# Expert weights per slot tile copied by VectorE into rings, a changed order of ranking, and lots of four and four batches

## The diff under test

VectorE copies both up and down weights of each slot tile into rings of four buffers, with the expert numbers of a body loaded together at its start. The DMAs of up weights on the queues of SyncE and ScalarE and the register load on TensorE are gone. The lots are 4 and 4 batches (5 and 5 bodies), 9 instead of 12 tiles are scattered inside the LRU stage, and in layer 0 the second lot is ranked before the first rows are turned.

```diff
--- before.py
+++ after.py
@@ -26,7 +26,7 @@
 F1 = 4
 H, DH = 16, 8
 HG = 4
-GROUPS = (3, 5)
+GROUPS = (4, 4)
 NG = len(GROUPS)
 FIRST = [sum(GROUPS[:g]) for g in range(NG)]
 GS = [-(-(2 * TB * n + E - 1) // 8) * 8 for n in GROUPS]
@@ -391,7 +391,7 @@
                                     in_=s.XN[:, j, :], in_offset=None).then_inc(s.scattered[g], 16)
 
 
-TURN_TILES, FRONT_TILES = 3, 12
+TURN_TILES, FRONT_TILES = 3, 9
 
 
 def lru_block(nc, s, A, sem, sb):
@@ -952,7 +952,8 @@
     scattered, stored = s.scattered, sems("stored", 2)
     sums = s.sums = Sums(sem, layer)
 
-    x_load, w_load, loaded = s.x_load, s.w_load, 16 * BODIES * layer
+    x_load, loaded = s.x_load, 16 * BODIES * layer
+    up_ready, down_ready = sem("up_ready" + tag), sem("down_ready" + tag)
     (x_turned, xT_ready, hid_ready, gelu_done, y_ready, yb_ready) = (
         sem(n + tag) for n in ("x_turned", "xT_ready", "hid_ready", "gelu_done", "y_ready", "yb_ready"))
     x_done = None
@@ -969,18 +970,22 @@
     W2 = (s.w2T if layer == 0 else s.down)[:, :, :].rearrange("p (e c) d -> p e (c d)", c=NC)
     xrows = [x.rearrange("(n p) d -> p n d", p=P) for x in s.xslots]
     yrows = [y.rearrange("(n p) d -> p n d", p=P) for y in s.yslots]
-    xt, xT, wst, hb, yb, YG = s.xt, s.xT, s.wst, s.hb, s.yb, s.YG
+    xt, xT, hb, yb, YG = s.xt, s.xT, s.hb, s.yb, s.YG
+    up, down = s.wst[0:RING], s.wst[RING:2 * RING]
     flat = lambda t: t.rearrange("p j d -> p (j d)")
 
 
-    def expert(eng, i, t):
-
-        return eng.value_load(s.te[0:1, bass.ds(BT * i + t, 1)], min_val=0, max_val=E - 1)
+    def numbers(eng, first, count):
+
+        _, values = nc.values_load_multi_w_load_instructions(
+            s.te[0:1, bass.ds(first, count)], engines=[eng.engine], min_val=0, max_val=E - 1,
+            skip_runtime_bounds_check_because="place() writes min(count of ends, E - 1), which lies in 0 to E - 1")
+        return values
 
     with nc.Block() as block:
         @block.sync
         def _(sp):
-            def loads(g, n, start=False):
+            def loads(g, n):
 
 
                 i = n + BODY0[g]
@@ -988,14 +993,6 @@
 
                     wait_apart(sp, x_turned, 2 * i + (r + 1))
                     sp.dma_start(xt[r][:, :, :], xrows[g][:, bass.ds(BT * n + TB * r, TB), :]).then_inc(x_load[r], 16)
-                    for t in range(TB * r, TB * r + TB):
-                        if layer == 0 and t % 2 and not start:
-                            continue
-
-                        wait_apart(sp, hid_ready, BT * i + (t + 1))
-                        e = expert(sp, i, t)
-                        sp.dma_start(wst[t][:, :], W1[:, bass.ds(e, 1), :].rearrange("p e f -> p (e f)"))\
-                          .then_inc(w_load[t], 16)
 
             def stores(g, n):
 
@@ -1007,7 +1004,7 @@
             for g in range(NG):
 
                 sp.wait_ge(scattered[g], 16 * 2 * TB * GROUPS[g] * (layer + 1))
-                loads(g, 0, start=g == 0)
+                loads(g, 0)
                 if g > 0:
                     stores(g - 1, GB[g - 1] - 1)
                 with sp.Fori(0, GB[g] - 1) as n:
@@ -1057,11 +1054,11 @@
                 act.activation(s.top[:, 1, :], s.top[:, 1, :], ACT.Exp).then_inc(exp_ready, 1)
                 warm(act, s, 0, ACT.Gelu)
 
-            def body(i, more):
+            def body(i):
+                if layer == 1:
+                    of_tile = numbers(act, BT * i, BT)
                 for t in range(BT):
-                    if layer == 1:
-                        e = expert(act, i, t)
-                    act.wait_ge(hid_ready, BT * i + (t + 1 + BT))
+                    act.wait_ge(hid_ready, BT * i + (t + 1 + RING))
 
                     act.wait_ge(y_ready, BT * i + (t + 1))
                     if layer == 0:
@@ -1069,21 +1066,13 @@
                     else:
                         for c in range(NC):
                             m = act.activation(hb[t % RING][:, c * P:c * P + P], psH[t % RING][:, c * P:c * P + P], ACT.Gelu,
-                                               bias=s.upb[:, bass.ds(e * NC + c, 1)])
+                                               bias=s.upb[:, bass.ds(of_tile[t] * NC + c, 1)])
                     m.then_inc(gelu_done, 1)
-                    if layer == 0 and t % 2 and more:
-
-                        e = expert(act, i + 1, t)
-                        act.dma_start(wst[t][:, :], W1[:, bass.ds(e, 1), :].rearrange("p e f -> p (e f)")).then_inc(w_load[t], 16)
-
-            for start, end in ((0, GB[0] - 1), (GB[0] - 1, BODIES - 1)):
-                if layer == 0 and start:
-
-                    act.wait_ge(s.placed, NG)
-                with act.Fori(start, end) as i:
-                    warm(act, s, i + (BODIES + B - 2 if layer else 1), ACT.Gelu)
-                    body(i, True)
-            body(BODIES - 1, False)
+
+            with act.Fori(0, BODIES - 1) as i:
+                warm(act, s, i + (BODIES + B - 2 if layer else 1), ACT.Gelu)
+                body(i)
+            body(BODIES - 1)
             if layer == 1:
                 for b in range(GD, B):
                     shared(b)
@@ -1114,14 +1103,46 @@
                     dve.wait_ge(stored[r], 16 * i)
                 dve.tensor_copy(flat(yb[r][:, :, :]), psY[r]).then_inc(yb_ready, 1)
 
+            def copy_up(i, t, e):
+
+                dve.wait_ge(hid_ready, BT * i + (t + 1))
+                dve.tensor_copy(up[t % RING][:, :], W1[:, bass.ds(e, 1), :].rearrange("p e f -> p (e f)")).then_inc(up_ready, 1)
+
+            def copy_down(i, t, e):
+
+                dve.wait_ge(y_ready, BT * i + (t + 1))
+                dve.tensor_copy(down[t % RING][:, :], W2[:, bass.ds(e, 1), :].rearrange("p e f -> p (e f)")).then_inc(down_ready, 1)
+
+            UPS = RING + 2
+
             def body(i, more):
-                outputs(i, 0)
-                if more:
-                    turned(i + 1, 0)
-                    turned(i + 1, 1)
-                outputs(i, 1)
+
+                of_tile = numbers(dve, BT * i + RING, BT + 2 if more else RING)
+                for t in range(BT):
+                    if t == TB - 1 and more:
+                        turned(i + 1, 0)
+                    if t == BT - 2 and more:
+                        turned(i + 1, 1)
+                    if t + UPS < BT or more:
+                        copy_up(i, t + UPS, of_tile[t + UPS - RING])
+                    if t + RING < BT or more:
+                        copy_down(i, t + RING, of_tile[t])
+                    if t % TB == TB - 1:
+                        outputs(i, t // TB)
+
+            def first_weights():
+                of_tile = numbers(dve, 0, UPS)
+                for t in range(RING):
+                    copy_up(0, t, of_tile[t])
+                for t in range(RING):
+                    copy_down(0, t, of_tile[t])
+                for r in two:
+                    turned(0, r)
+                for t in range(RING, UPS):
+                    copy_up(0, t, of_tile[t])
 
             if layer == 1:
+                dve.wait_ge(s.w1_in, 32)
                 for b in range(GD):
                     gates(b)
                     shared(b)
@@ -1130,11 +1151,10 @@
                 top_of(dve, s, link, 1, 0)
                 top_of(dve, s, link, 1, 1)
                 dve.tensor_tensor(s.top[:, 1, :], s.top[:, 1, :], s.top[:, 0, :], ALU.subtract).then_inc(exp_in, 1)
-            for r in two:
-                turned(0, r)
-            if layer == 0:
                 read_rank(dve, s, 1, bank(7))
                 place(dve, s, link, 1)
+            first_weights()
+            if layer == 0:
                 dve.wait_ge(exp_ready, 1)
                 dve.wait_ge(s.placed, NG)
                 link(dve.tensor_scalar(s.gt[:, :], s.top[:, 1, :], 1.0, None, ALU.add))
@@ -1163,7 +1183,7 @@
             if layer == 1:
                 pe.wait_ge(s.w1_in, 32)
             pe.sem_inc(x_turned, 2)
-            pe.sem_inc(hid_ready, BT)
+            pe.sem_inc(hid_ready, RING)
             pe.sem_inc(y_ready, RING)
 
             def gates(b):
@@ -1210,26 +1230,26 @@
 
             def first(i, t):
                 r = t // TB
-                pe.wait_ge(w_load[t], 16 * i + (loaded + 16))
+                pe.wait_ge(up_ready, BT * i + (t + 1))
                 if t % TB == 0:
                     pe.wait_ge(xT_ready, 2 * i + (r + 1))
 
                 pe.wait_ge(gelu_done, BT * i + (t + 1))
                 for c in range(NC):
-                    m = pe.matmul(psH[t % RING][:, c * P:c * P + P], wst[t][:, c * P:c * P + P],
+                    m = pe.matmul(psH[t % RING][:, c * P:c * P + P], up[t % RING][:, c * P:c * P + P],
                                   xT[r][:, (t % TB) * P:(t % TB) * P + P], start=True, stop=True)
                 m.then_inc(hid_ready, 1)
 
             def second(i, t):
                 r = t // TB
-                e = expert(pe, i, t)
+                pe.wait_ge(down_ready, BT * i + (t + 1))
```

(7 more changed lines are left out.)

## The computation

```
logits = tokens @ router_w.T                      # layer 0, 128 -> 256 -> 128
topv, topi = jax.lax.top_k(logits, 2)
for e in range(8):
    h = jax.nn.gelu(tokens @ w1[e].T, approximate=False)
    out = out + gate[:, e:e + 1] * (h @ w2[e].T)
...
up = jnp.einsum('th,ehi->tei', xf, up_w) + up_b   # layer 1, 128 -> 512 -> 128
hact = jax.nn.gelu(up, approximate=False)
eo = jnp.einsum('tei,eih->teh', hact, down_w) + down_b
shared = (gelu(xf @ sw_up + sb_up) @ sw_down + sb_down) * 0.1
out = shared + combined                            # then divided by its row maximum
```

## The kernel as it stood

| | kernel before |
|---|---|
| median time (lowest, highest) | 1024.76 us (1019.99, 1027.22) |
| profiled execution, its span | 1024.64 us, 1022.9 us |
| TensorE busy | 836.2 us, 82% |
| VectorE busy | 550.4 us, 54% |
| ScalarE busy | 479.2 us, 47% |
| GpSimd busy | 412.4 us, 40% |
| weight loads of the layer 0 down matmuls: idle before them with nothing seen that they waited for | 23.4 us |
| one scatter on GpSimd, from start to start (64 in each layer) | 1.26 us |

### Profiler output for the unedited kernel

The page is one execution under the profiler, slowest core; times in us unless marked ns, Lnnn a source line. Parts: engine busy times, 40 slices in busy tenths (PEclk is TensorE's granted clock), DMA queues, the critical chain, the costliest instruction groups (busy, mean ns, idle before and its releaser), DMA issues. The chain is left out here.

```text
span 1022.9 us, 20501 instructions
## 1 busy us (share of the span) xinstructions
PE 836.2 (82%) x5585; PEld 611.7 (60%) x5586; DVE 550.4 (54%) x1204; ACT 479.2 (47%) x1001; POOL 412.4 (40%) x520
## 2 busy tenths in 40 slices
PE   2798748288825989999999999995728999999995
PEld 2576547276712555655556565553616999999764
DVE  4579452022563798777777777763661111134265
ACT  3375522022211456677676766664312455555420
POOL 3564817635017831323323232221147740700374
PEclk9999959789966899999999999997559999999996
DMA  5920137357505322121221312100003666765222
GB/s 162 362 60 13 42 116 217 96 172 203 169 21 156 121 58 86 39 93 40 98 76 50 102 34 94 47 1 1 1 26 109 221 231 209 243 204 196 75 70 62
DMA packets 105197, 111.94 MB, mean 109 GB/s; under 512 B 12416, under 2 KB 74558, under 8 KB 105150
## 3 DMA queue, kind: packets, MB, share of 16 engines
q1 hardware_dynamic: 90978, 89.43, 27.3%
q0 software_dynamic: 8192, 16.79, 5.8%
q10 hardware_dynamic: 5980, 5.14, 1.6%
HBM read 41.06 MB, written 38.80 MB: 78 GB/s over the span
## 5 line engine op out<-in xcount | busy, mean ns | idle before, releaser
L1574 ACT ACTIVATE Pb<-ps,low 128x512 f32<-128x512 f32 x320 | 216.3, 688 | 137.5 <-PE ps L1673 88.2
L902 POOL DMA_INDIRECT YG<-yslots,slot x128 | 126.9, 991 | 149.8 <-DMA yslots<-yb 112.1
L1452 DVE TENSOR_REDUCE m<-ps 128x4 f32<-128x1024 f32 x128 | 156.2, 1221 | 54.7 <-PE ps L1650 35.7
L1673 PE MATMUL ps<-Q,KZ 128*128 128x128 f32 (+3 forms) x512 | 173.7, 400 | 4.7 <-ACT Pb L1574 4.0
L390 POOL DMA_INDIRECT xslots<-XN,slot x128 | 123.4, 964 | 86.3 <-DVE slot L381 46.4
L1376 POOL TENSOR_SCALAR_AFFINE_SELECT Pb<-Pb 128x512 f32<-128x512 f32 (+1 forms) x84 | 67.6, 804 | 191.4 <-ACT Pb L1574 190.8
L1673 PEld LDWEIGHTS ps<-Q,KZ 128*128 128x128 f32 x512 | 93.3, 192 | 82.1 <-ACT Pb L1574 55.8
L1219 PE MATMUL ps<-xT,wst 128*128 128x128 f32 x960 | 137.4, 281 | 1.4 <-DVE rk L344 0.9
L1650 PE MATMUL ps<-KZ,Q 128*128 128x512 f32 x320 | 118.4, 449 | 12.9 <-DMA KZ<-terms 8.6
L1071 ACT ACTIVATE hb<-ps,upb 128x128 f32<-128x128 f32 x320 | 91.3, 368 | 74.4 <-PE ps L1219 73.0
L1219 PEld LDWEIGHTS ps<-xT,wst 128*128 128x128 f32 x960 | 123.2, 197 | 3.2 <-issue 2.0
(11 more groups left out here) (254 smaller groups left out, 1203.9 us busy)
## 6 DMA issues: line engine op xcount, KB each, us to landing
wst<-up SPq DMA_DIRECT2D x80, 256.0 KB
xt<-xslots SPq DMA_DIRECT2D x40, 256.0 KB
yslots<-yb SPq DMA_DIRECT2D x40, 256.0 KB, 2.4
terms<-high SPq DMA_DIRECT2D x32, 256.0 KB, 2.2
Q<-terms SPq DMA_DIRECT2D x128, 48.0 KB
KZ<-terms SPq DMA_DIRECT2D x128, 48.0 KB
wst<-w1T SPq DMA_DIRECT2D x44, 128.0 KB
wst<-w1T ACTq DMA_DIRECT2D x36, 128.0 KB
```

The lines of the kernel that those rows point to most:

```text
L902: pool.indirect_dma_start(out=s.YG[:, TB * w + j, k, :], out_offset=None, in_=s.yslots[group][:, :], in_offset=bass.IndirectOffsetOnAxis(a ...
L1452: w = dve.tensor_reduce(top[:, :, (TB + 1, 3, TB, None, 1)[u]], ps.rearrange("p (t g k) -> p g t k", t=2, g=HG), AX.XY, ALU.max)
L1574: act.activation(Pb[:, NCH * (gg % 2) + c, :], bank(4 + c % 2), ACT.Exp, bias=s.low[:, :], scale=DH ** -0.5)\
L1673: w = pe.matmul(ps[:, col:col + T - kt * P], KZ[:, HG * gg + g, kt * P:kt * P + P], Q2[gg % 2][:, kt * P:T], start=True, stop=not masked)
```

## On the chip

Change in run time: -1.2%.

The changed kernel takes 1009.58 us (median of 20 runs, 1005.23 to 1018.96) against 1021.59 us for the kernel before in the same comparison (20 runs, 1018.66 to 1027.22). The ratio is 0.9882, 95% interval 0.9867 to 0.9896: 12 us faster. The two profiled executions took 1009.49 and 1024.64 us, with spans of 1007.5 and 1022.9 us.

What follows compares the result with a forecast made beforehand. Layer 0 was taken as bound by TensorE's work plus waits for rows and expert-number loads, layer 1 by TensorE (99% busy). About -21 us in layer 0 and +12 in layer 1 net -9: 1015 us, range 1001 to 1029.

Steps and rivals of the forecast that it cites:

- Layer 0, the length of a body: Layer 0: a body of eight slot tiles goes from 12.3 us to 10.4 us with the loads moved to VectorE.
- Layer 0, the copies: Layer 0, VectorE: 250 ns for a 128x256 copy, 4 us a body, which fits except beside the three combines.
- The 4 us set aside for the combines among the last bodies: Layer 0: VectorE's copies don't fit beside the three combines of 3.9 us each, so 4 us are lost.
- the start +17.6 us: Layer 0: the first lot needs 14 more scatters of 1.26 us after the LRU stage, so it starts 17.6 us later.
- the gap between the lots: Layer 0: the 19.3 us wait between lots goes, as five bodies (52 us) outlast 32 scatters (40 us).
- nine bodies: Layer 0: nine body periods are shortened by 1.9 us each, 17 us in all.
- the cold first one of the second lot: Layer 0: the cold first body of the second lot saves 3 us.
- the first body: Layer 0: the cold first body saves its 3 us of routing.
- Layer 1: Layer 1 expert stage: copies instead of DMAs give nothing with TensorE 99% busy; it loses about 12 us.
- The first weights: Layer 1: the first weights are copied before the first xT, which costs 4 us.
- two combines run behind the last evacuation, so +6 us: End of layer 1: with lots of four, two combines run behind the last shared evacuation instead of one, costing 6 us.
- The way to the other side: Number loads and 16 copies hold VectorE: layer 0 stays at 12.3 us a body, layer 1's grow 1 us; 1036 us.

## Afterwards

### Why the prediction was right, and where its terms were off

The forecast was 1015 us, 9 to 10 us of gain, in a range of 1001 to 1029; the kernel took 1009.58 us against 1021.59, 12 us less. The sign and the place were right: layer 0 gains, layer 1 gives a part back. The range was wide, though: the kernel before lies inside it. Three terms were far off. The bodies of layer 0 shortened by half of what was forecast, its first body by more than twice as much, and layer 1 lost less than forecast. These partly cancelled, and that the total came so near is in part luck.

**The main cause.** The kernel is faster because layer 0's expert bodies no longer contain TensorE's loads of expert numbers, because the second lot is ranked while TensorE waits for its first rows, and because lots of four and four batches leave no gap in which that gain is lost. Each was put back alone in the changed kernel. With the down weights of layer 0 read in place again, one number load per tile on TensorE, the kernel took 1019.94 us (its ratio to the kernel before 0.9961 instead of 0.9882, so 8 of the 12 us were gone, 5 to 11 by the interval), its weight loads idled 23.7 us on issue again, and a body took 12.5 us instead of 11.5. With the ranking back behind the first rows it took 1016.53 us (0.9954, 7 us gone; the traces account for 3 of them). With the old lots of three and five it took 1015.08 us (0.993, 5 us gone). Together that is more than 12, so the three lean on each other. The lots alone in the kernel before made it 0.3% slower. The reason is in the traces: with the old lots TensorE still stood 13.45 us before the second lot's rows, and 8.85 us at the start for the ranking and the first weights; with the new lots and the old weights the gap was gone, but the start came about 20 us later, and the two cancelled.

**Layer 0, the length of a body.** Forecast: 12.3 to 10.4 us, set by five tiles of 1.0 us, an evacuation of 0.7 and 4.4 us of store and load. (The three make 10.1.) The mechanism is right: with the loads of rows issued ahead of the stores a body fell to 8.02 us and the kernel to 995.24 us, TensorE busy throughout in the bodies away from the combines. The sizes were near too: in the body that starts at 187.42 us it is 6.0 us to the last evacuation, 0.7 for it and 4.2 until the next transposes, 10.8 in all. But a body measured 11.5 us on average. After some of the waits for rows, now 2.3 to 3.8 us long instead of 0.5 to 1.4, the granted clock was 0.57 to 0.64 over the next 3 us, which made bodies of 10.5 to 10.9 us into bodies of 12.2 to 12.5. Of eight bodies measured three were of this kind; a fourth took 12.1 us, as its load of rows took 4.0 us from issue to the transposes instead of 3.0 to 3.2. So the step that was missing is that a wait can slow the work behind it: 1.6 us a time, 0.6 us a body on average. Which waits do so can't be told from their length alone: in the changed kernel and three others with such bodies the clock was low after all five waits of 3.6 us or more, and after eight of 26 waits of 2.2 to 2.9 us. The page of the Trainium skill "TensorE: Matmul & The Clock Gate", section "HAM oscillation — how this bites in real kernels", describes loops in which each wait for a DMA drops TensorE to its slow clock; this trace agrees for some of the waits (12.46 us with the drop, 10.82 without).

**Layer 0, the copies.** Forecast: 250 ns for a copy of 128x256 and room for 16 of them. Measured: a median of 294 ns for the up copies, and 427 ns for 128x512, as the rows of the kernel before had it (426). Room there was: at 8.02 us a body VectorE was 83% busy. The 4 us set aside for the combines among the last bodies don't show in the changed kernel, where TensorE waits for rows anyway; with the rows loaded ahead they do, as 7.5 us in three waits for weights. "VectorE: DVE Perf Modes" of the Trainium skill, section "Mode 2×_2P — use both read ports for one tensor", says that a float32 copy with both ends in SBUF runs at twice the basic rate, and one that reads PSUM does not. The trace agrees in the direction: 427 ns for 128x512 within SBUF, 691 ns out of PSUM, a factor of 1.6 for the whole instruction.

**Layer 0, the sum.** Forecast: the start +17.6 us, the gap between the lots -19.3, nine bodies -17 and the cold first one of the second lot -3, the first body -3, the combines +4. Measured: the start +20.8 (+19.5 with the lots alone); of the wait of 19.3 us 2.25 are left, no more than before any body; eight bodies -8.1 together beside that gap (100.4 to 92.3 us); the first body -8.0 (15.4 to 7.4), of which the ranking, put back alone, takes some 5 back. In all layer 0 gained 15.8 us up to attention's first transposes, where 21 were forecast.

**Layer 1.** Forecast: +12 us; measured: +3.8. (The 99% for which TensorE was said to be busy in its bodies are 97% by the figure for 850 to 900 us, 48.66 of 50 us; nothing hangs on it.) The first weights were to cost 4 us, and from the last shared evacuation to the first down matmul it took 9.7 us instead of 5.0. But only 2.3 of these 4.7 us are the copies. The other 2.4 are the clock: behind the wait for the copies the first 24 up matmuls, up to the first down matmul, ran at a granted clock of 0.51, in the kernel before at 1.00. The kernel before, and the changed one:

```profile
798.16 2.92 PE L1219 MATMUL ps<-xT,wst 128*128 128x128 f32 x24 [0.39 <-issue]
```

```profile
792.20 5.32 PE L1239 MATMUL ps<-xT,wst 128*128 128x128 f32 x24 [2.68 <-issue]
```

It was so in all six profiled kernels with the copies (5.2 to 5.5 us) and in neither of the two without them (2.9 us). So this number was right by a cost that the forecast did not have. The bodies behind took 2 us less, where 2 more were forecast.

The end was the other term: "two combines run behind the last evacuation, so +6 us". It took one chain for the only one. GpSimd's gathers of the second lot, 32 of them behind the last body, end just before the last combine, and with just one combine behind the last evacuation the kernel took 1009.5 us, no less, as VectorE then waited 3.37 us for the last gather. From TensorE's last matmul to the end it is 14.3 to 14.4 us in all five profiled kernels with two combines there, and 12.2 and 12.3 in two of the three with one, so the second combine costs about 2 us. The third, with 8.9 us, is the kernel before, and it is short only because TensorE came late there: its last shared batch ran at a low clock. The windows of it, kernel before (clock 0.54):

```profile
1003.60:1013.90 10.30, 10.27 (x40) 8.50 (x40) 5.07 (x9) 0.00 (x0) 6.83 (x7) 0.54 0.26 72
```

and the changed kernel (clock 1.00), the same 40 matmuls in 6 us:

```profile
987.00:993.00 6.00, 5.95 (x40) 5.04 (x40) 5.10 (x9) 0.00 (x0) 4.78 (x5) 1.00 0.17 44
```

From the start of these matmuls to the end it is 19.3 us before and 20.5 after, so the end costs 1.2 us and not 6. This batch was slow in three and fast in five of the eight profiled kernels, without a relation to what was changed. In the kernel before the last gather hid most of it (the end came 11.6 us behind its issue, and 10.6 with the old lots and a fast batch); with two combines behind it a slow batch costs 4 us (15.5 us from that gather to the end instead of 11.3, in both such traces). So the profiled execution of the changed kernel was lucky by these 4 us.

**Attention** had no term and took 3.4 us less in the changed profile. Over all kernels it took 450.3 to 456.4 us. The four at 454.4 and above, both kernels with the old lots and two with the new ones, had a granted clock of 0.81 to 0.86 in its first 100 us, the four at 450.3 to 451.0 one of 0.88 to 0.91. So the difference goes with the clock there; what sets it is open, and it is not counted as an effect.

**The way to the other side.** VectorE held up by number loads and 16 copies so that bodies stay at 12.3 us: not seen. VectorE could carry a body without a combine in 8 us. (Its price was too low by its own terms: 17 us of bodies taken back and ten bodies longer by 1 us, put on 1015, make 1042 us and not 1036.)

### What to carry to other kernels

When a stage is bound by a cycle through several engines and a queue, taking work from one engine shortens the cycle only to the rest of it; look next at what the queue does between the last result and the next load, since here the order of two DMAs on one queue, put right on top of the change, was worth more (16 us) than the change itself (12 us). A change that speeds up a part ahead of a fixed appointment (here the second lot's scatters) pays in full only if the appointment is moved too, and either part alone may measure as little or as a loss. Before blaming the last instructions of an engine for the end, check whether their inputs would have been there any sooner. And before counting a wait as only its own length, look at the granted clock behind it.

### What was not expected of the hardware

Waits of about the same length on TensorE had different consequences: after one of 2.76 us the next 3.7 us ran at a granted clock of 0.57, after one of 2.60 us all ran at 1.00, and after one of only 2.25 us the next 3 us ran at 0.64. Also not expected: a slow clock can fall on a stretch in which TensorE is busy nearly all the time (10.27 of 10.30 us at 0.54 in the last shared batch of the kernel before), after short waits of under 1 us each; behind such waits the same batch ran at 1.00 in five of the eight profiled kernels.
